# Causal attention on TensorE: projected halves made one step earlier, two VectorE orders exchanged

## The diff under test

TensorE's queue makes the half that ScalarE copies in step u + 1 already in its step u, between the scores of step u + 3 and the values of step u - 1; the half of step 0 is made ahead of the loop. (The second half of a last step still stands behind the values.) On VectorE the reciprocal of the row sums goes ahead of the low part, and the low part of a value half goes ahead of the row additions. No operation is added or taken away, no buffer, no wait is changed.

```diff
--- before.py
+++ after.py
@@ -1276,8 +1276,8 @@
             r, k = u % RING, len(PIECES[u % PER])
             need(dve, s_hi, u + 1)
             turned_done(dve, u - RING)
+            done.step(nc.vector.reciprocal(rinv[:, u, 0:k], rowsum[:, u, 0:k]))
             nc.vector.tensor_tensor(p_lo[r][:], bank_of(u)[:], p_hi[r][:], ALU.subtract).then_inc(s_lo, 1)
-            done.step(nc.vector.reciprocal(rinv[:, u, 0:k], rowsum[:, u, 0:k]))
 
         def dve_add(dve, u, done, inverted):
 
@@ -1359,14 +1359,16 @@
                 need(pe, s_xlo, B)
                 for u in range(SLOTS):
                     pe_scores(pe, u)
+                for n, i, h in plan(0):
+                    pe_proj(pe, n, i, h)
                 for u in range(NU + 1):
-                    for n, i, h in plan(u)[:1]:
-                        pe_proj(pe, n, i, h)
                     if u + SLOTS < NU:
                         pe_scores(pe, u + SLOTS)
+                    for n, i, h in plan(u + 1)[:1]:
+                        pe_proj(pe, n, i, h)
                     if u >= 1:
                         pe_values(pe, u - 1)
-                    for n, i, h in plan(u)[1:]:
+                    for n, i, h in plan(u + 1)[1:]:
                         pe_proj(pe, n, i, h)
 
             @block.vector
@@ -1402,13 +1404,13 @@
                         inverted.append(done.at)
                     if u + 2 < NU:
                         dve_max(dve, u + 2)
+                    for n, i, h in plan(u):
+                        if i >= ROT:
+                            dve_v_low(dve, n, i, h)
                     if u >= 2:
                         dve_add(dve, u - 2, done, inverted[u - 2])
                         if (u - 1) % PER_SEQ == 0:
                             dve_finish(dve, (u - 1) // PER_SEQ - 1)
-                    for n, i, h in plan(u):
-                        if i >= ROT:
-                            dve_v_low(dve, n, i, h)
 
             @block.scalar
             def _(act):
```

## The program it belongs to

```python
x = x + _L0_attn_b_ref(_layernorm(x, axis=-1), Wq, Wk, Wv, Wo)

def _L0_attn_b_ref(hidden_states, Wq, Wk, Wv, Wo):
    q = (hidden_states @ Wq).reshape(b, t, NH, D).transpose(0, 2, 1, 3)
    k = (hidden_states @ Wk).reshape(b, t, NKV, D).transpose(0, 2, 1, 3)
    v = (hidden_states @ Wv).reshape(b, t, NKV, D).transpose(0, 2, 1, 3)
    q = q * cos + _rotate_half(q) * sin
    k = k * cos + _rotate_half(k) * sin
    k = jnp.repeat(k, groups, axis=1)
    v = jnp.repeat(v, groups, axis=1)
    attn = jnp.einsum('bhtd,bhsd->bhts', q, k) * scale
    attn = jnp.where(causal, -jnp.inf, attn)
    attn = jax.nn.softmax(attn, axis=-1)
    out = jnp.einsum('bhts,bhsd->bhtd', attn, v)
    out = out.transpose(0, 2, 1, 3).reshape(b, t, NH * D)
    return out @ Wo
```

## Baseline

| | us |
|---|---|
| time, median of 3 (lowest to highest) | 1384.54 (1379.53 to 1384.88) |
| profiled execution, its own time | 1380.3 |
| its span in the profile | 1378.5 |
| busy: PE, DVE, ACT, POOL | 1002.9, 1036.5, 645.7, 849.0 |
| DMA queue q1, share of 16 engines' span | 47.1% |

### One profiled run, no edit

The page is one execution under the profiler, slowest core; times in us unless marked ns, Lnnn a source line. Parts: engine busy times, 40 slices in busy tenths (PEclk is TensorE's granted clock), DMA queues, the critical chain, the costliest instruction groups (busy, mean ns, idle before and its releaser), DMA issues. The chain is left out here.

```text
span 1378.5 us, 30046 instructions
## 1 busy us (share of the span) xinstructions
PE 1002.9 (73%) x11610; PEld 775.2 (56%) x11610; DVE 1036.5 (75%) x2242; ACT 645.7 (47%) x1233; POOL 849.0 (62%) x436
## 2 busy tenths in 40 slices
PE   3654333399995588897888888988998543279997
PEld 1221222298885256565666656656666433169997
DVE  5697788478885467778877787778878777758886
ACT  2786100143332366676756666666677410034442
POOL 0455014575530699889989989888898010676650
PEclk9998555599998689999999999999999955579999
DMA  8000200011100189999999999999999620011111
GB/s 287 1 0 0 62 0 1 17 36 27 29 21 1 46 153 150 165 161 162 166 151 182 167 175 155 173 153 169 162 166 184 112 59 1 1 39 31 45 45 33
DMA packets 336133, 127.08 MB, mean 92 GB/s; under 512 B 309248, under 2 KB 326656, under 8 KB 335744
## 3 DMA queue, kind: packets, MB, share of 16 engines
q1 hardware_dynamic: 331904, 116.87, 47.1%
q0 software_dynamic: 4096, 8.40, 2.3%
HBM read 18.26 MB, written 6.29 MB: 18 GB/s over the span
## 5 line engine op out<-in xcount | busy, mean ns | idle before, releaser
L1264 PE MATMUL psO<-v_hi,pT_hi 128*128 128x128 f16 x1152 | 206.6, 223 | 66.8 <-DMA pT_lo<-p_lo 65.3
L956 POOL DMA_INDIRECT xg<-xn,idx x128 | 181.7, 1419 | 113.1 <-PE psX L967 65.1
L1279 DVE TENSOR_TENSOR p_lo<-psS,p_hi 128x1024 f16<-128x1024 f32 x144 | 176.1, 1223 | 78.9 <-ACT p_hi L1325 77.2
L1264 PE MATMUL psO<-v_hi,pT_lo 128*128 128x128 f16 x1152 | 206.7, 223 | 0.0
L1264 PE MATMUL psO<-v_lo,pT_hi 128*128 128x128 f16 x1152 | 206.4, 222 | 0.0
L1317 ACT ACTIVATE psS<-psS,nmax 128x1024 f32<-128x1024 f32 (+7 forms) x256 | 184.5, 725 | 9.6 <-DVE nmax L1272 9.5
L1272 DVE TENSOR_REDUCE nmax<-psS 128x1 f32<-128x1024 f32 (+7 forms) x256 | 180.8, 744 | 6.3 <-PE psS L1231 6.3
L1264 PEld LDWEIGHTS psO<-v_hi,pT_hi 128*128 128x128 f16 x1152 | 114.5, 99 | 87.4 <-DMA pT_lo<-p_lo 78.2
L1473 POOL TENSOR_TENSOR turned<-straight,cos 128x1024 f32<-128x1024 f32 x48 | 112.8, 2350 | 68.7 <-ACT straight L1333 68.7
L1325 ACT ACTIVATE p_hi<-psS 128x1024 f16<-128x1024 f32 x144 | 147.0, 1021 | 0.3
L1475 POOL TENSOR_TENSOR swapped<-swapped,sin 128x1024 f32<-128x1024 f32 x48 | 112.7, 2347 | 39.7 <-DMA swapped<-straight 36.4
(11 more groups left out here) (233 smaller groups left out, 3021.2 us busy)
## 6 DMA issues: line engine op xcount, KB each, us to landing
swapped<-straight SPq DMA_DIRECT2D x96, 256.0 KB, 3.8
w_raw<-in_w SPq DMA_DIRECT2D x2, 2048.0 KB, 10.4
xn<-xs SPq DMA_DIRECT2D x8, 512.0 KB, 3.2
pT_hi<-p_hi SPq DMA_TRANSPOSE x144, 3.7
pT_lo<-p_lo SPq DMA_TRANSPOSE x144, 3.4
x<-in_x SPq DMA_DIRECT2D x4, 512.0 KB, 5.6
xg<-xn,idx POOLq DMA_INDIRECT x128, 3.1
out<-x SPq DMA_DIRECT2D x4, 512.0 KB, 3.4
```

The lines of the kernel that those rows point to most:

```text
L956: pool.indirect_dma_start(xg[n % XB][:, c, :], None, xn_dram, bass.IndirectOffsetOnAxis(ap=idx[:, c, n:n + 1], axis=0)).then_inc(s_xg[n % ...
L1264: last = pe.matmul(psO[:, z * P:(z + 1) * P], p[:, at + i, :], v[r][:, i, cols], start=(i == 0 and m == 0), stop=(i == q and m == 2))
L1279: nc.vector.tensor_tensor(p_lo[r][:], bank_of(u)[:], p_hi[r][:], ALU.subtract).then_inc(s_lo, 1)
```

## Forecast, written ahead of the run

No engine was taken as full; the nearly full DMA queue ran dry behind late halves. About 2 us back in nine steps, over some 15 groups 30 us, gave 1354 us, range 1326 to 1384.

## Timing with the edit

The edit saved 3.2% of the run time.

The changed kernel takes 1339.71 us (median of 4 runs, 1334.86 to 1341.5) against 1383.45 us of before (4 runs, 1379.53 to 1384.88). The ratio is 0.9683, with a 95% interval of 0.9649 to 0.9716: about 44 us less. The span of the profiled execution falls from 1378.5 to 1338.6 us, 39.9 us.

What follows compares the result with a forecast made beforehand.

Steps and rivals of the forecast that it cites:

- a late half holds up p_hi: TensorE's queue: the half, behind values of two steps earlier, stands ahead of p_hi; the DMA queue runs dry, 2.6 us hole.
- the queue was nearly full and not full: DMA queue in the changed stage: share 0.99, read as nearly full and not as full, as records can overlap.
- the gain per group: Nine steps of the changed stage: about 2 us back, over some 15 groups 30 us.
- one pause of 2.6 us in a value step: DMA queue, 710.68 to 713.25: no transpose runs; the half made a step ahead was to close this hole.
- new waits: Transposes waiting for the values that free the ring (80.6 us already) and GpSimd's little room take part of the saving.
- the prediction's nine steps: The stage with the change: about 40.5 us for nine steps, with no engine full in it.
- GpSimd's room of 6.2 us in a group: GpSimd is busy 34.3 of 40.5 us in nine steps; only 6.2 us of room, so less gain was counted.
- VectorE's orders are worth nothing: Reciprocal, value halves and additions on VectorE: tenths of a microsecond move between two waits each step; given no gain.
- The risk: TensorE stops 0.3 us before the early half in 144 steps: 43 us cost, about 1398 us; slower by over 0.5%: chance 0.10.

## Looking back

### Why the prediction was right in its outcome and too small in its sum

**The main cause.** The kernel is faster because the DMA queue of transposes and swaps stands still less, and it stood still because projected halves (512 columns of keys, queries or values of the next group) came late out of TensorE's queue. In thirteen groups of nine steps the pauses between the DMA queue's rows fell from 61.4 to 19.0 us, and the stretch from 499.2 to 459.5 us; the time that its rows fill stayed at 438 to 441 us. The largest single place is the end of a group: the second key half of the next group was the last thing in TensorE's queue, the swap that needs it (the key swap, two DMAs that exchange the two halves of the partitions) stands in the DMA queue ahead of the next transposes, and the pauses ahead of that swap fell from 38.5 to 13.1 us. With TensorE's order changed alone the kernel takes 1340.33 us against 1382.62 us, which is the whole gain. The granted clock of TensorE was 0.98 over the thirteen groups in both kernels, so it is not the cause.

**Right, and only a part: a late half holds up p_hi.** The prediction said that a half behind the values holds up p_hi (the f16 copy of the exponentials that a transpose reads) and leaves the DMA queue dry. This happens in the steps of the value halves: with only these made early, the pauses outside the key swap fell from 22.9 to 8.2 us, and the kernel took 1377.84 us, 5.2 less. The larger path is another one. At the end of a group p_hi was ready at 679.37 us and its transpose had to wait behind a swap until 683.16 us, as the swap's own input was late. With only the key and query halves early, the pauses ahead of that swap fell from 38.5 to 7.9 us, the others stayed (22.9 and 23.4 us), and the kernel took 1351.31 us, 31.7 less.

**Right: the queue was nearly full and not full.** The DMA share of 0.99 was read as leaving a little room. It rose to 1.09 over seven groups, and the traffic from 165 to 181 GB/s.

**Too small: the gain per group.** The prediction counted about 2 us in nine steps and 15 groups, 30 us. Measured are (499.2 - 459.5) / 13 = 3.1 us a group, 39.7 us in thirteen groups. The term was sized from one pause of 2.6 us in a value step, with a part of it taken off for new waits. That pause was not a usual one (window, length; busy of PE, PEld, DVE, ACT, POOL; PEclk, DMA share, GB/s):

```profile
708.20:711.40 3.20, 3.20 (x27) 2.85 (x25) 0.70 (x2) 0.00 (x0) 3.20 (x2) 0.50 1.03 223
```

The granted clock was 0.50 (1.2 of 2.4 GHz) in these 3.2 us, in which TensorE made the values and the late half, after it had stood 2.94 us for a transpose. The 40.5 us of the prediction's nine steps were likewise the longest of the thirteen groups (40.57 us from swap to swap, against 499.2 / 13 = 38.4). All pauses outside the key swap were 22.9 us in thirteen groups, and 17.0 / 13 = 1.3 us a group of them went, less than the 2 us counted. The pause ahead of the key swap, 38.5 / 13 = 3.0 us a group, was not in the sum at all, and 25.4 / 13 = 2.0 us a group of it went. So it is in part luck that 30 us came as near as it did to the 44 measured: a term a little too large stood in for one that was missing. How much of the missing one belongs to the two halves of the last step and how much to the key and query halves of the first four steps stays open, as they were only moved together.

**Wrong as a limit: GpSimd.** The prediction took GpSimd's room of 6.2 us in a group as one reason to count less. In the changed kernel GpSimd is busy 240.2 of 246.2 us of seven groups. With a fifth of its operations in this block left out it was busy 193.3 us and the groups took 245.9 us: no change. Its busy time is not what sets the pace. The Trainium skill (Perfetto Trace Analysis, Identifying the Most-Contended Engine) takes the engine with the highest occupancy as the one to optimize first, and calls occupancy a fair measure for GpSimd; here that would point to GpSimd, and the measurement decides against it. The Trainium skill (Perfetto Trace Analysis, What "DMA-bound" means) names the issuing engine's track, solid with DMA rows, as a sign of a DMA bound. The trace agrees: rows of that queue, with pauses of at most 0.15 us, fill 440.5 of 459.5 us. That this queue is the limit of the changed kernel is not shown, as no run gave it less to do.

**Right in the changed kernel, wrong beside it: VectorE's orders are worth nothing.** With them and TensorE's new order the kernel takes 1339.71 us, without them 1340.33 us. With TensorE's old order they cost 18 us (1400.23 us). VectorE's wait for the high part of a value half then grows from 23.4 to 58.3 us, and TensorE waits 22.7 us for the row additions, which it did not before. I read it as the low part of a late value half holding up the additions; the two orders were not tried apart.

**The risk did not come.** The way to a slower kernel was a stop of TensorE ahead of the early half, until psP (the one PSUM buffer of the halves) is empty, with the values behind it. TensorE's weight loads waited 20.9 + 6.3 + 1.9 = 29.1 us for psP before and 4.4 + 6.2 + 1.9 = 12.5 us after. With the scores moved ahead of the half and the half left in its own step, the kernel takes 1501.21 us, since low part, scores, half, copy and p_hi then make one loop of 5.11 us in each step. So the new order of scores and half needs the step ahead; the step ahead with the old order was not tried.

### What to carry to other kernels

Where several engines feed an in-order DMA queue, add up the pauses between the queue's own rows, place by place in the repeating pattern and over many groups, before sizing a change. Here the largest sum of pauses (38.5 us) was not at the place of the one long wait that was taken as the sample, and that wait fell in a stretch of lower granted clock. The sum is a guide and no exact account: with the two VectorE orders changed alone the pauses grew by 27.1 us and the stretch by 16.0 us. An operation that many others stand behind is better tried a whole step ahead of its consumer, as here moving it within its step closed a loop (1501 us) and moving it by a step gained (1340 us). A high busy share, even 98%, is not yet a limit: leave a part of that engine's work out and look whether the groups get shorter.

### What the runs showed that I had not expected

The two exchanged VectorE orders change the time by 0.6 us, within the noise, or cost 18 us, depending only on TensorE's queue. And the gains of parts do not add up: making key and query halves early gives 31.7 us alone, value halves 5.2 us alone, and both 42.3 us. As long as the key half is late, 8.7 us of the 14.7 us of pauses saved in the value steps come back ahead of the key swap.
